# Column sums of the rounded context: added up on GpSimd, four products left on PE

### Which function is being tuned?

```python
def fake_quant(x, scale, zp):
    s = scale.reshape(())
    z = zp.reshape(())
    q = jnp.clip(jnp.round(x / s + z), QMIN, QMAX)
    return (q - z) * s
q1 = fake_quant(x1, x1_scale, x1_zp)      # x1 = layernorm(x), (2, 512, 1024)
q2 = fake_quant(x2, x2_scale, x2_zp)      # x2 = ctx, (2, 1024, 1024)
return jnp.matmul(q1, q2)
...
x = x + jnp.tanh(g_xattn[0]) * _L0_xattn_ref(_layernorm(x, axis=-1), ctx_4096, ...)
x = x + jnp.tanh(g_ffn[0]) * _L0_ffn_ref(_layernorm(x, axis=-1), ...)
x = x + jnp.tanh(g_xattn[1]) * _L1_xattn_ref(_layernorm(x, axis=-1), ctx_4096, ctx_4096, ...)
x = x + jnp.tanh(g_ffn[1]) * _L1_ffn_ref(_layernorm(x, axis=-1), ...)
```

### What does the change do?

After each context tile is rounded, GpSimd adds it in float16 to a running sum of its batch, two tiles behind its own affine work; the last two additions follow the last affine. The rounded tiles hold whole numbers (value less 128), and so do their sums over the eight tiles. A running sum has 1024 columns; batch 0's lies in a free part of `tail`, batch 1's in the last tile's columns of `xT_hi`, so the transposing DMA that fills those columns (`xt1(T - 1)`) now waits for the column sums. PE then needs one product for each batch and half: four in place of 32.

```diff
+        r2_sum = [tail[:, 512:1024].bitcast(F16).rearrange("p (k t) -> p k t", k=KD), xT_hi[:, :, bass.ts(T - 1, P)]]
...
             after_wd(7)
+            sp.wait_ge(s["c2_mm"], 2 * B)
             xt1(T - 1)
...
+            def sum_tile(u):
+
+                pool.wait_ge(s["cq_done"], u + 1)
+                dst, r2u = r2_sum[u // KD], r2[:, u, :].rearrange("p (k t) -> p k t", k=KD)
+                first = u % KD == 1
+                if not first:
+                    pool.drain()
+                other = r2[:, u - 1, :].rearrange("p (k t) -> p k t", k=KD) if first else dst
+                nc.gpsimd.tensor_tensor(dst, other, r2u, ALU.add).then_inc(s["c2_add"], 1)
+
             for u in range(U):
                 ctx_affine(u)
+                if u >= 3 and (u - 2) % KD > 0:
+                    sum_tile(u - 2)
+            sum_tile(U - 2)
+            sum_tile(U - 1)
             for t in range(5):
                 add_c2(t)
...
             def c2_sum(n):
 
-                if n == 0:
-                    pe.wait_ge(s["cq_done"], U)
+                pe.wait_ge(s["c2_add"], (KD - 1) * (n // 2 + 1))
                 pe.wait_ge(s["v_ev"], U - TB + n + 1)
-                for k in range(KD):
-                    m = pe.matmul(bank[n], ones16[:, :],
-                                  r2[:, KD * (n // 2) + k, (n % 2) * H2:(n % 2 + 1) * H2], start=(k == 0),
-                                  stop=(k == KD - 1))
-                m.then_inc(s["c2_mm"], 1)
+                pe.matmul(bank[n], ones16[:, :], r2_sum[n // 2][:, TB * (n % 2):TB * (n % 2 + 1), :],
+                          start=True, stop=True).then_inc(s["c2_mm"], 1)
```

More of the change, by code:

```diff
@@ L187, in build @@
             kv_mm k_hi k_lo v_ev k_st v_st
-            ln1_stat ln1_sd ln1_aff ln1_u ln1_q ln1_ready xt1_ev0 xt1_ev1 c1_ok x_c1 c2_mm c2_ev x_c2
+            ln1_stat ln1_sd ln1_aff ln1_u ln1_q ln1_ready xt1_ev0 xt1_ev1 c1_ok x_c1 c2_add c2_mm c2_ev x_c2
             ab_mm ab_ev
```

### What did one profiled run look like?

The page is one execution under the profiler, slowest core; times in us unless marked ns, Lnnn a source line. Parts: engine busy times, 40 slices in busy tenths (PEclk is TensorE's granted clock), DMA queues, the critical chain, the costliest instruction groups (busy, mean ns, idle before and its releaser), DMA issues.

```text
span 857.9 us, 14034 instructions
## 1 busy us (share of the span) xinstructions
PE 826.9 (96%) x4498; PEld 333.9 (39%) x4498; DVE 589.9 (69%) x850; ACT 448.3 (52%) x741; POOL 535.6 (62%) x235
## 2 busy tenths in 40 slices
PE   8799899899999999999999999999999989999998
PEld 7467644344444432222222222222222213444443
DVE  6886848988488557888888888888888500455622
ACT  4445445555322147777777777777777772111200
POOL 6455329966442417888889888888988886211200
PEclk9989999999999989999999999999999999999999
DMA  7999943336995213554464455456454334122341
GB/s 251 308 241 265 210 150 106 97 86 117 238 228 167 92 59 84 106 127 108 109 133 104 107 103 126 95 125 132 101 113 99 81 68 99 23 52 49 60 137 73
DMA packets 120822, 107.81 MB, mean 126 GB/s; under 512 B 85324, under 2 KB 105804, under 8 KB 116684
## 3 DMA queue, kind: packets, MB, share of 16 engines
q1 hardware_dynamic: 115120, 71.59, 32.1%
q0 software_dynamic: 4608, 33.56, 19.4%
q10 hardware_dynamic: 1052, 2.10, 0.8%
HBM read 41.55 MB, written 12.58 MB: 63 GB/s over the span
## 4 chain that ended last, share of the span: by engine, by line
PE 65%; POOL 10%; issue 7%; DMA 7%; POOLq 3%; DVE 3%; ACT 2%; DVEq 1%; ACTq 0%
PE sbank L1670 10%; PE sbank L1661 9%; PE mpair L1601 9%; POOL wraw L599 6%; DMA tail<-wraw 5%; POOLq L493 3%; PE sbank L1471 3%; PE sbank L1472 3%; PE sbank L1473 3%; PE sbank L1737 3%; PE sbank L1741 3%; PE sbank L1752 3%; PE sbank L1754 3%; PE sbank L1739 3%; POOL xT_lo L494 2%
## 5 line engine op out<-in xcount | busy, mean ns | idle before, releaser
L1333 DVE TENSOR_REDUCE mx<-mpair 128x1 f32<-128x1024 f32 x256 | 302.2, 1216 | 64.2 <-PE mpair L1601 63.2
L891 ACT ACTIVATE regC<-sbank 128x512 f32<-128x512 f32 x512 | 278.1, 594 | 107.6 <-PE sbank L1661 105.6
L1661 PE MATMUL sbank<-regD 98*128 98x512 f16 x512 | 179.5, 386 | 7.9 <-ACT regC L891 5.6
L599 POOL TENSOR_TENSOR wraw<-regC 128x2048 f32<-128x2048 f32 x32 | 148.9, 4652 | 28.6 <-DMA tail<-wraw 17.6
L1601 PE MATMUL mpair<-regD 96*128 96x512 f16 x512 | 157.3, 383 | 0.9 <-DVE mx L1333 0.3
L1670 PE MATMUL sbank<-regC,regD 128*32 128x512 f32 x1024 | 137.2, 608 | 1.0 <-ACT regC L891 1.0
L1661 PEld LDWEIGHTS sbank<-regD 98*128 98x128 f16 x512 | 48.7, 97 | 187.2 <-ACT regC L891 145.9
L599 POOL TENSOR_TENSOR regD<-regC 128x2048 f32<-128x2048 f32 x16 | 75.6, 4727 | 19.5 <-ACT regC L891 19.5
L599 POOL TENSOR_TENSOR tail<-regC 128x2048 f32<-128x2048 f32 x16 | 76.8, 4801 | 0.2 <-ACT regC L891 0.2
L1601 PEld LDWEIGHTS mpair<-regD 96*128 96x128 f16 x512 | 48.0, 98 | 55.1 <-DVE mx L1333 13.8
L492 POOL TENSOR_SCALAR xT_lo<-xT_lo,sc 128x1024 f32<-128x1024 f32 x16 | 30.1, 1878 | 43.7 <-DVE X L1001 35.4
(11 more groups left out here) (185 smaller groups left out, 1255.4 us busy)
## 6 DMA issues: line engine op xcount, KB each, us to landing
regD<-wraw POOLq DMA_DIRECT2D x16, 1024.0 KB, 7.0
tail<-wraw POOLq DMA_DIRECT2D x16, 1024.0 KB, 6.9
xT_lo<-in_ctx SPq DMA_DIRECT2D x16, 512.0 KB, 4.7
wraw<-in_L_ffn_W_int SPq DMA_DIRECT2D x8, 512.0 KB, 4.7
X<-in_x SPq DMA_DIRECT2D x4, 1024.0 KB, 7.2
wraw<-in_L_xattn_Wq SPq DMA_DIRECT2D x8, 512.0 KB, 3.7
wraw<-in_L_xattn_Wo SPq DMA_DIRECT2D x8, 512.0 KB, 4.3
regD<-q_hi_scratch SPq DMA_DIRECT2D x32, 128.0 KB, 2.4
```

Source lines behind the costliest of these rows:

```text
L599: nc.gpsimd.tensor_tensor(p_sum[pr if pr < 3 else 1][:, :, :], probs[:, (2 * pr) % 4, :, :], probs[:, (2 * pr) % 4 + 1, :, :], ALU.add).th ...
L891: nc.scalar.activation(probs[:, kt % 4, h, :], bank[4 + h % 2], ACT.Exp, scale=SCALE).then_inc(s["exp_ok"], 1)
L1333: v.tensor_reduce(mx[m][:, bass.ds(n, 1)] if par is not None else mx[m][:, n:n + 1], slot[:, :, :], AX.XY, ALU.max).then_inc(s["mx_red"], 1)
L1661: pe.matmul(bank[4 + h % 2], kst[par][0:98, kt * P:(kt + 1) * P], qst[par][0:98, h * 512:(h + 1) * 512], start=True, stop=True).then_inc(s ...
```

### What were the times without the change?

| | |
|---|---|
| median of 3 runs | 858.91 us (858.64 to 860.24) |
| profiled execution, its own time | 859.74 us |
| its span | 857.9 us |
| PE busy | 826.9 us (96%) |
| VectorE busy | 589.9 us (69%) |
| GpSimd busy | 535.6 us (62%) |
| ScalarE busy | 448.3 us (52%) |

### What did the forecast say?

The prediction took c2's evictions, hanging on the last load of x, and VectorE's k eviction as gates, then VectorE's layernorm work from 133 us on. It took 858.9 less about 0.5, giving 858.4 us, range 856.4 to 861.0.

### What happened to the run time?

Run time went up by 0.75%.

The kernel after the change took 866.69 us (865.62 to 867.91) against 859.1 us of the kernel before on the same chip: a ratio of 1.0075, with a 95% interval of 1.006 to 1.009. The profiled execution has a span of 864.2 us against 857.9 us. Of the 6.3 us between the two traces 5.6 are there at 135 us, where the second group of stage a begins, so most of the loss is made before it, in the context stage.

The account below looks back on a forecast made before the run.

Parts of the forecast that it names:

- the additions were priced as GpSimd's time only: Context stage: 14 additions on GpSimd at 2.3 us each, set against 23.67 us of idle time before its first c2 addition.
- so the sums should not wait: End of context stage: three additions, 7 us, follow the last affine and end near 109, before the sums start at 112.92.
- The rival: Context stage: additions hold affines and slow VectorE, last x load 2 us later, lower clock: 862 us; chance of slower 0.22.
- The gates behind the sums: Before stage a: c2 evictions and VectorE's k eviction free its banks, so most of PE's 6.05 us is not passed on.
- a gain of 1.3 us at most: Second stage-a group: its banks are freed at 127.98 by VectorE's k eviction, against its start at 129.33.
- the 6.05 us: Column sums on PE: with 28 of 32 products removed, at 0.216 us each, PE is done 6.05 us sooner.
- The 2.2 us that the prediction allows for the first group: First stage-a group: waits for c2's evictions, so it starts near 123.5 instead of 125.88, gaining 2.2 us at most.
- The charge for a lower clock: Stage a: after about 3.9 us of PE idle, a group takes 5.30 instead of 3.45 us, costing 1.85 us.
- the net gain of the products: Whole kernel: PE's saving, after gates and clock charge, passes on 0.3 to 1.3 us, taken as about 0.5 us.

### Why the prediction missed

**The forecast was 858.4 us, no real change, with a range up to 861.0; the kernel took 866.7 us.** The main cause of the loss is the 14 additions on GpSimd: made without being used they cost 1.34% (871.7 against 860.6 us). They act to a large part through VectorE, and mostly in the first of the two batches: with its seven additions alone and half of the products saved the kernel lost 1.06% (0.69 to 1.44%), with the second batch's seven alone 0.19% (0.05 to 0.32%).

**The step that failed: the additions were priced as GpSimd's time only.** The prediction took 2.3 us for one (they took 2.45 us on average, 34.3 us for the 14), found idle time for them ahead of the column sums, and closed with "so the sums should not wait". That is true, the last addition ended at 119.5 us and the sums began at 123.6. But it looked at the wrong waiter. An addition runs beside VectorE, and VectorE's rounding, subtraction and scaling wait while it runs: the subtraction of a context tile took 3.14 us where it overlapped one and 1.21 us where not, and an operation on two columns, 0.17 us before, took 1.57 us. The three forms (rounding, subtraction, scaling) took 13.3 us more over the stage. In the first batch VectorE had little slack for it: from 20 to 40 us it had been busy for 88% of the time before the change, and was busy for all of it, blocked time included, after it. The eighth context tile's affine, which waits for VectorE, began 5.7 us late, PE's longest wait grew from 4.5 to 9.7 us, and the last load of x, on which the end of the stage hangs, landed at 119.3 instead of 112.6 us.

The Trainium skill has the rule, in "SBUF — State Buffer", section "Who interferes with whom": VectorE's second pair of ports is GpSimd's only one, and whoever issues first gets "the shared pair for the whole instruction; the other fully blocks". By that section of the Trainium skill two kinds of VectorE instructions want it: those in a two-port mode, which tensor_scalar can enter, and those with two inputs in SBUF, these only against a GpSimd instruction that reads. The traces agree: tensor_scalar (the rounding) and the subtraction of two SBUF tiles were blocked, the statistics (667 against 669 ns) and the subtraction with an operand in PSUM (678 against 680 ns) were not, and where single-column writes, which read nothing, stood in the place of an addition, the SBUF subtraction stayed at 1.21 us while a tensor_scalar grew from 0.68 to 1.29.

The trace of before had already shown it. GpSimd adds c2 and the bias to x there while VectorE clips a tile of the second layernorm, and the clip takes 0.37 us at 181.03, where GpSimd has nothing to do (from 177.1 to 184.6 us), and 2.42 us at 152.22, where it starts within an addition. GpSimd's and VectorE's timelines of the kernel before, one after the other:

```profile
149.66 2.38 POOL L501 TENSOR_TENSOR X<-X,xT_lo 128x1024 f32<-128x1024 f32 x1
151.97 2.38 POOL L521 TENSOR_TENSOR X<-X,tail 128x1024 f32<-128x1024 f32 x1
```

```profile
152.22 2.42 DVE L1233 TENSOR_SCALAR r<-r 128x1024 f16<-128x1024 f16 x1
...
181.03 0.37 DVE L1233 TENSOR_SCALAR tail<-tail 128x1024 f16<-128x1024 f16 x1
```

**The rival was named, but as an unlikely one and too small.** The prediction's way to a slower kernel was that the additions hold the tiles' affines and slow VectorE, so that the last load of x comes 2 us later: 862 us, with a chance of 0.22 for anything slower. Mechanism and place were right; the load came 6.7 us later. How much of the loss is GpSimd being held and how much VectorE being blocked was measured with single-column writes that hold GpSimd about as long as the additions but read nothing: against the kernel before, the one with these writes was 0.22% slower, with the additions it is 0.75% slower, and with neither 0.26% faster. So the two parts are some 0.5% each, with an uncertainty of 0.25%, and their exact shares stay open. In the single traces only the blocked part is clear: counted from the second tile's affine, the load came after 99.1 to 102.2 us in the four traces without additions, the one with GpSimd held as long included, and after 107.0 us in the kernel after the change.

**The gates behind the sums: right.** The prediction had the evictions of c2 hang on the last load of x and not on PE. They begin 9.65 us after that load lands in before (122.26 less 112.61) and 9.69 us after it in the kernel after the change, although in the latter ScalarE also waited 1.21 us for PE's keys on the way. For the second stage-a group the prediction allowed a gain of 1.3 us at most. Counted from the landing of that load, the group began after 16.6 us before the change and after 15.4 to 15.5 us in all four traces in which PE made only four products, with the additions, without them and with writes in their place: 1.1 us sooner. With the four products and no additions the kernel took 857.8 us against 860.6, 0.26% faster (0.08 to 0.45%), and not the 0.7% of the 6.05 us that PE saves. (The 2.2 us that the prediction allows for the first group go by its start in the timeline, 125.72; the 125.88 beside them would give 2.4.)

**The charge for a lower clock: wrong.** The prediction expected 3.9 us of idle time of PE ahead of stage a and 1.85 us of cost behind it. In two traces of kernels with four products and no additions (one with nothing in their place, one with 24 single-column writes for each) PE idled 1.2 and 1.3 us there, its granted clock stayed at 1.00 (2.4 GHz), and the first group took 3.63 us, not 5.30:

```profile
128.08 3.63 PE L1592 MATMUL mpair<-regR,xT_hi 128*128 128x512 f16 x16 [1.21 <-ACT xT_lo L747]
122.26 3.63 PE L1596 MATMUL mpair<-regR,xT_hi 128*128 128x512 f16 x16 [1.26 <-ACT xT_lo L752]
```

The idle time was shorter because the sums began 2.6 to 2.7 us after the last load of x had landed, not 0.15 us after it as in before. So the net gain of the products was put at 0.5 us; it measured 2.2 us, with an interval from 0.7 to 3.9. The traces account for 1.1 us of it; the rest is not explained, and may be noise.

**What of the 6.05 us passes on depends on how late PE is.** With the additions in place the same four products are worth 0.59% (871.7 against 866.7 us, as ratios 1.0134 and 1.0075), about 5 us. With the additions and all 32 products the sums begin 3.0 us after the last load of x lands (123.38 against 120.35), in before 0.15 us after it, so PE comes behind the gates and its own time counts: the second stage-a group began 19.4 us after that load, and 15.5 us with the additions and four products.

### What carries over to other kernels?

Work moved to GpSimd is not paid in GpSimd's time alone: while an addition ran here, VectorE's instructions that round, scale or clip in SBUF, or combine two SBUF tiles, waited for its end. So count each overlap with such an instruction at what is left of the GpSimd instruction. Look in the trace before for instructions of VectorE that take much longer in one place than in another (here 2.42 against 0.37 us) and see what GpSimd did then. And ask which engine the stage waits for at each point: here GpSimd had 23.7 us of idle time before its first addition of c2, but eleven of the 14 additions ran ahead of the last affine, where VectorE's work sets the pace.

### What did the runs show of the hardware that I had not expected?

Single-column writes on GpSimd, one after the other, take about 0.04 us each (58 in 2.2 us), though each is shown as some 0.1 us long; they overlap. And a VectorE instruction on two columns was blocked for 1.4 us (1.57 us instead of 0.17), against 1.9 us for the subtraction on 1024 columns (3.14 instead of 1.21), so the small steps of a layernorm are exposed as well as its large ones.
